# A perceiver block in one kernel: cross-attention start reordered, last self-attention tile put ahead of the scaling, feed-forward weights turned group by group

### What is the reference?

```python
x = x + xattn(ctx, ctx, layernorm(x), lens, lens)   # 16 heads of 16, K and V from 32 x 1601 x 256, masks by length, softmax
x = x + attn(layernorm(x))                          # 64 rows a batch, causal, position bias, softmax, projection, then a layer norm
x = x + ffn(layernorm(x))                           # inner width 768

def act_qdq(x):                                     # one scale from the maximum of the whole tensor
    scale = max(max(abs(x)) / 32767, 1e-12)
    return clip(round(x / scale), -32768, 32767) * scale

def ffn(x):
    x = act_qdq(x)
    up, gate = act_qdq(x @ dq(w_up).T), act_qdq(x @ dq(w_gate).T)
    gate = act_qdq(gate * fixed_qdq_u16(sigmoid(gate)))
    return act_qdq(gate * up) @ dq(w_down).T        # dq: 4-bit weights with one scale for each block of 32
```

### What does the change do?

In cross-attention the high halves of the weights and of the first context move from VectorE to ScalarE and the low half of the first context from GpSimd to VectorE, in two parts, so that keys can start on the first; the query mask of the first chunk stands ahead of that; keys of the first two batches take both their float32 copy and their high half from ScalarE. Idle matmuls are put ahead of the first products. The list `FIRST` is reordered, with the values first; the constant rows of the second stack are copied by DMA from the first and no longer filled by GpSimd. In self-attention ScalarE's centring and second normalisation of earlier tiles are put behind the last tile's probabilities, the weighting of tiles 8 to 13 is in two pieces, and one maximum and two transposes move to a later place. In the feed-forward stage the first eight gate chunks alternate between the two first output tiles; the ten groups of weights are turned one at a time ahead of gate chunks 12 to 21; four up tiles are made integer before the gate's scale is known, and the first gate tile's integers are made by VectorE.

```diff
+START = [("K", 0), ("QH", 0), ("K", 1), ("K", 2), ("K", 3), ("K", 4), ("K", 5), ("K", 6)]
 FIRST = [
...
+    ("V", 0), ("SQ", 1), ("V", 1), ("RW", 1), ("QM", 1), ("V", 2), ("V", 3), ("TN", 1), ("CH", 0), ("RW", 2),
+    ("V", 4), ("QS", 0), ("MX", 0), ("MX", 1), ("QY", 1), ("MX", 2), ("MX", 3), ("TN", 2), ("RW", 3), ("MX", 4),
+    ("MX", 5), ("V", 5), ("MX", 6), ("MX", 7), ("QY", 2), ("MX", 8), ("MX", 9), ("TN", 3), ("MX", 10), ("MX", 11),
+    ("V", 6), ("MX", 12), ("MX", 13), ("QY", 3), ("MX", 14), ("MX", 15), ("K", 0), ("MX", 16), ("MX", 17), ("K", 1),
+    ("MX", 18), ("MX", 19), ("K", 2), ("MX", 20), ("MX", 21), ("K", 3), ("MX", 22), ("MX", 23), ("K", 4), ("MX", 24),
+    ("MX", 25), ("MT", 0), ("K", 5), ("K", 6),
 ]
+EARLY_K = 2
...
+    def ctx_part(n, i):
+
+        return n + 1 if n == 0 and i < 4 else n + 2
...
     def items(b):
 
+        if b == -2:
+            return START
...
-        if kind == "K":
+        if kind == "K" and b + 2 < EARLY_K:
+            need(eng, k_hi, PER["K"] * (b + 2) + i + 1)
+        elif kind == "K":
...
         sp.dma_start(X[:, 0:EARLY, :], x[:, 0:EARLY, :]).then_inc(in_x0, 16)
+        sp.dma_start(W_RAW[1], dram["wq_t"].rearrange("(k p) n -> p k n", p=P)).then_inc(in_wq, 16)
         sp.dma_start(W_RAW[0], dram["wk_t"].rearrange("(k p) n -> p k n", p=P)).then_inc(in_wk, 16)
         load(0)
         sp.dma_start(X[:, EARLY:TILES, :], x[:, EARLY:TILES, :]).then_inc(in_x1, 16)
+        load(1)
         sp.wait_ge(mask_ready, 1)
         sp.dma_start(dram["kmask"], KMH).then_inc(mask_out, 16)
-        load(1)
...
+        sp.dma_start(STK_MEM[1][ROW_M:ROW_MASK, :], STK_MEM[0][ROW_M:ROW_MASK, :]).then_inc(stk_m, 16)
...
+            if n < EARLY_K:
+                pool.wait_ge(k_hi, PER["K"] * n + i + 1)
+                pool.tensor_tensor(K_LO[:, m, lo:hi], k32, K_HI[:, m, lo:hi], ALU.subtract).then_inc(k_lo, 1)
+                return
...
-            pool.wait_ge(ctx_hi, n + 1)
+            pool.wait_ge(ctx_hi, n + 2)
+            if n == 1:
+                pool.wait_ge(qs_ready, 2)
...
-        pool.wait_ge(constant, STK_ONES[0])
+        pool.wait_ge(constant, STK_ONES)
         body(-2)
...
-        pool.memset(STK_MEM[1][ROW_M:ROW_MASK, :].bitcast(F32), ones).then_inc(constant, 1)
-        pool.wait_ge(constant, STK_ONES[1])
-        body(0)
-        pool.wait_ge(k_lo, 3 * PER["K"])
-        pool.memset(QSTK[ROW_M:ROW_MASK, :, CH:ROWS].bitcast(F32), 0.0).then_inc(q_zero, 1)
-        pool.wait_ge(q_zero, 1)
-        for b in range(1, B):
+        for b in range(B):
...
+        def idle(count):
+
+            for _ in range(count):
+                pe.matmul(W_PS[2][:, 0:2 * P], MCOL[:, 0:SQ].bitcast(F16), MCOL[:, :].bitcast(F16), start=True, stop=True)
+
+        pe.wait_ge(constant, 1)
+        idle(18)
+        pe.wait_ge(in_cst, 16 * 4)
         turn(0)
+        idle(10)
         query(0)
...
+        def w_high(raw, hi, landed):
+
+            act.wait_ge(landed, 16)
+            nc.scalar.activation(hi, raw, ACT.Copy, scale=W_SCALE).then_inc(w_hi, 1)
...
+                    if n < EARLY_K:
...
+                        for s, m in enumerate(range(ms.start, ms.stop)):
+                            last = nc.scalar.activation(K_HI[:, m, lo:hi], bank[:, s * LAST:s * LAST + hi - lo], ACT.Identity,
+                                                        bias=BK[:, m:m + 1], scale=1 / W_SCALE)
+                        last.then_inc(k_hi, 1)
+                elif kind == "QH":
+                    query_high(0)
...
+        w_high(W_RAW[1], WQ_HI, in_wq)
+        act.dma_start(TOKI, dram["tok"].broadcast_to([B, LK])).then_inc(in_tok, 16)
+        act.dma_start(W_RAW[2], dram["wv_t"].rearrange("(k p) n -> p k n", p=P)).then_inc(in_wv, 16)
+        act.dma_start(BV[:, :], dram["bv"].rearrange("(a d) -> a d", a=1).broadcast_to([P, D])).then_inc(in_b, 16)
         normal_high(0)
-        query_high(0)
-        act.wait_ge(in_b, 16 * 5)
+        w_high(W_RAW[0], WK_HI[:, :, :], in_wk)
+        act.wait_ge(in_ctx, 16 * KT)
+        for lo, hi in ((0, HALF), (HALF, LK)):
+            nc.scalar.activation(CTX_HI[:, 0, :, lo:hi], CTX[:, :, lo:hi], ACT.Copy).then_inc(ctx_hi, 1)
+        w_high(W_RAW[2], WV_HI[:, :, :], in_wv)
+        act.wait_ge(in_b, 16 * 2)
         body(-2)
...
         early, first = statistics(list(range(EARLY)), in_x0, 0)
-        split_w(W_RAW[1], WQ_HI, WQ_LO, in_wq, 0)
         inverse_deviation(dve, VE[:, early], SD[:, early], RSTD[:, early], VT[:, early], stat, root, 1, first)
         for t in range(EARLY):
             dve.tensor_scalar(XN[:, t % 4, :], X[:, t, :], MV[:, t, 0:1], RSTD[:, t:t + 1],
                               ALU.subtract, ALU.mult).then_inc(xn_ready, 1)
-        split_w(W_RAW[0], WK_HI[:, :, :], WK_LO[:, :, :], in_wk, 3)
-        body(-2)
-        dve.wait_ge(in_cst, 16)
-        dve.wait_ge(in_b, 16 * 5)
-        dve.tensor_copy(LEN[:, :], LENI[:, :]).then_inc(len_step, 1)
-        dve.tensor_scalar(BQ[:, :], BQ[:, :], W_SCALE, None, ALU.mult).then_inc(len_step, 1)
-        dve.tensor_copy(LENP[:, :], LENPI[:, :]).then_inc(len_step, 1)
-        dve.wait_ge(len_step, 3)
+        w_low(W_RAW[1], WQ_HI, WQ_LO, WQ_DONE)
+        dve.wait_ge(in_cst, 16 * 4)
+        dve.tensor_copy(LEN[:, :], LENI[:, :]).then_inc(zeroed, 1)
+        dve.tensor_scalar(BQ[:, :], BQ[:, :], W_SCALE, None, ALU.mult).then_inc(zeroed, 1)
+        dve.tensor_copy(LENP[:, :], LENPI[:, :]).then_inc(zeroed, 1)
+        dve.wait_ge(zeroed, 5)
         query_mask(0, CH, 0)
         normal_low(0)
+        w_low(W_RAW[0], WK_HI[:, :, :], WK_LO[:, :, :], WK_DONE)
+        for h, (lo, hi) in enumerate(((0, HALF), (HALF, LK))):
+            dve.wait_ge(ctx_hi, h + 1)
+            dve.tensor_tensor(CTX_LO[:, 0, :, lo:hi], CTX[:, :, lo:hi], CTX_HI[:, 0, :, lo:hi], ALU.subtract).then_inc(ctx_lo, 1)
         query_rows(0)
+        dve.wait_ge(in_tok, 16)
+        dve.tensor_scalar(KMH, TOKI, LENP[:, 0:1], -MASK, ALU.is_ge, ALU.mult).then_inc(mask_ready, 1)
         dve.wait_ge(q_hi, 1)
         dve.tensor_tensor(XT_LO[:, :, 0:CH], Q32[0], XT_HI[:, :, 0:CH], ALU.subtract).then_inc(q_lo0, 1)
-        dve.wait_ge(in_tok, 16)
-        dve.tensor_scalar(KMH, TOKI, LENP[:, 0:1], -MASK, ALU.is_ge, ALU.mult).then_inc(mask_ready, 1)
-        split_w(W_RAW[2], WV_HI[:, :, :], WV_LO[:, :, :], in_wv, 6)
+        w_low(W_RAW[2], WV_HI[:, :, :], WV_LO[:, :, :], WV_DONE)
         late, first = statistics(list(range(EARLY, TILES)), in_x1, LATE)
         inverse_deviation(dve, VE[:, late], SD[:, late], RSTD[:, late], VT[:, late], stat, root, 2, first)
         dve.scalar_tensor_tensor(NMR[:, late], MV[:, late, 0], -1.0, RSTD[:, late], ALU.mult, ALU.mult).then_inc(stat, 1)
-        query_mask(CH, ROWS, 3)
         for b in range(-1, B):
...
-ENDING = [("XT", 1, 0), ("XT", 1, 1), ("XT", 2, 0), ("XT", 2, 1), ("XT", 3, 0), ("XT", 3, 1)]
+ENDING = [("XT", 0, 0), ("XT", 0, 1), ("XT", 1, 0), ("XT", 1, 1), ("XT", 2, 0), ("XT", 2, 1), ("XT", 3, 0), ("XT", 3, 1)]
...
-WEIGHTED = {13: (0, 4), 14: (4, 8), 17: (8, 13)}
+WEIGHTED = {13: [(0, 4)], 14: [(4, 8)], 17: [(8, 10), (10, 13)]}
...
+            if s == 17:
+                act.wait_ge(sm["chain"], 2 * CHAIN)
+                centred(range(8, 10))
...
-            if s == 16:
-                act.wait_ge(sm["chain"], 2 * CHAIN)
-                centred(range(8, 13))
-                normal_again(range(0, 4))
             if s == 17:
-                normal_again(range(4, 8))
-        setup(ENDING[0])
-        setup(ENDING[1])
+                centred(range(10, 13))
+                normal_again(range(0, 8))
+        for x in ENDING[0:4]:
+            setup(x)
         act.wait_ge(sm["chain"], 3 * CHAIN)
         normal_again(range(8, 13))
-        setup(ENDING[2])
-        setup(ENDING[3])
+        for x in ENDING[4:6]:
+            setup(x)
         act.wait_ge(sm["chain"], 4 * CHAIN)
         normal_again(range(13, 16))
-        setup(ENDING[4])
-        setup(ENDING[5])
+        for x in ENDING[6:8]:
+            setup(x)
 
...
-                maximum(0)
                 add_weighted(2, 8, 13)
         dve.wait_ge(sm["y_stat"], 16 + 13)
         scale_rows(2)
+        maximum(0)
         add_rows(range(*GROUPS[2]))
...
-TURN = {8: 0, 16: 1}
+TURN = {12: (0, 0), 13: (0, 1), 14: (0, 2), 15: (0, 3),
+        16: (1, 0), 17: (1, 1), 18: (1, 2), 19: (1, 3), 20: (1, 4), 21: (1, 5)}
+UP_EARLY = 4
...
+    def place(i):
+
+        return (i % 2, i // 2) if i < 8 else (i // 4, i % 4)
+
     def unit(t, i):
-        return t[:, i // 4, i % 4 * CH:(i % 4 + 1) * CH]
+        f, c = place(i)
...
         for i in range(CHUNKS):
-            if i < 4:
-                pe.wait_ge(sm["xt_lo"], i + 1)
+            if i < 8:
+                pe.wait_ge(sm["xt_lo"], i // 2 + 1)
             if i in TURN:
-                turn_weight(TURN[i])
+                turn_weight(*TURN[i])
...
-        for f in range(FT):
+
+        def up_integer(f):
+
             if f:
```

(141 more changed lines are left out.)

17 lines of the change are left out of this document (6 added, 11 removed), and 7 rows, old and new, of tables (BESIDE, FIRST).

### What does the profiler show before the change?

How to read it: one execution, slowest core, us unless ns; L and a number is a source line. 1 busy time by engine, 2 the same in 40 slices (tenths; PEclk the granted TensorE clock), 3 DMA queues, 4 the chain that set the end, 5 groups by cost and what they waited for, 6 DMA issues and landing times. The chain is left out here.

```text
span 1580.8 us, 55267 instructions
## 1 busy us (share of the span) xinstructions
PE 1389.4 (88%) x24351; PEld 989.7 (63%) x24351; DVE 1061.8 (67%) x1681; ACT 881.5 (56%) x1195; POOL 789.2 (50%) x560
## 2 busy tenths in 40 slices
PE   4679999999999999999999999999997687459408
PEld 2457777777777777777777777777775355324107
DVE  7756666666666666666666666666664867785984
ACT  1445655665656565665556565656565565425742
POOL 4566555555655555555555555555530798420000
PEclk9899999999999999999999999999999898769859
DMA  4564444544444444444444444444421421010001
GB/s 150 145 137 137 107 107 110 128 120 120 117 127 132 107 107 116 121 124 122 114 136 121 107 107 120 124 124 114 117 65 53 131 54 27 1 41 0 1 0 54
DMA packets 90495, 155.97 MB, mean 99 GB/s; under 512 B 16704, under 2 KB 55496, under 8 KB 90256
## 3 DMA queue, kind: packets, MB, share of 16 engines
q1 hardware_dynamic: 88256, 150.92, 36.6%
q10 hardware_dynamic: 2000, 1.51, 0.4%
HBM read 60.95 MB, written 2.20 MB: 40 GB/s over the span
## 5 line engine op out<-in xcount | busy, mean ns | idle before, releaser
L645 DVE TENSOR_REDUCE MXP<-W_PS 128x1 f32<-128x512 f32 x768 | 510.7, 688 | 339.8 <-PE W_PS L456 338.7
L540 ACT ACTIVATE PR<-S_PS 128x1024 f32<-128x1024 f32 (+1 forms) x416 | 409.0, 1030 | 144.8 <-PE S_PS L404 142.8
L350 POOL TENSOR_TENSOR K_HI<-K,MCOL 128x512 f16<-128x512 f32 (+1 forms) x224 | 215.2, 961 | 282.8 <-ACT K L548 282.8
L356 POOL TENSOR_TENSOR CTX_LO<-CTX,CTX_HI 128x3202 f16<-128x3202 f32 x32 | 194.1, 6067 | 190.9 <-DVE CTX_HI L623 190.9
L456 PE MATMUL W_PS<-STK,QS 105*128 105x512 f16 (+1 forms) x1024 | 279.9, 336 | 10.1 <-POOL STK L377 6.1
L548 ACT ACTIVATE K<-W_PS,BK 128x512 f32<-128x512 f32 (+1 forms) x256 | 148.3, 593 | 175.9 <-PE W_PS L430 157.1
L404 PE MATMUL S_PS<-QS,STK 105*128 105x128 f16 (+1 forms) x3328 | 238.9, 220 | 4.2 <-ACT PR L540 2.9
L352 POOL TENSOR_TENSOR K_LO<-K,K_HI 128x512 f16<-128x512 f32 (+1 forms) x224 | 232.0, 1036 | 17.6
L404 PEld LDWEIGHTS S_PS<-QS,STK 105*128 105x128 f16 (+1 forms) x3328 | 210.4, 99 | 48.2 <-ACT PR L540 3.8
L439 PE MATMUL W_PS<-WV_HI,CTX_HI 128*128 128x256 f16 (+1 forms) x832 | 228.0, 274 | 2.8 <-ACT K L548 2.6
L439 PE MATMUL W_PS<-WV_HI,CTX_LO 128*128 128x256 f16 (+1 forms) x832 | 227.4, 273 | 0.0
(11 more groups left out here) (243 smaller groups left out, 1593.5 us busy)
## 6 DMA issues: line engine op xcount, KB each, us to landing
CTX<-in_ctx_t SPq DMA_DIRECT2D x64, 800.5 KB, 5.8
STK<-K_HI SPq DMA_DIRECT2D x256, 128.0 KB, 2.5
STK<-K_HI SPq DMA_DIRECT2D x256, 72.1 KB, 2.1
STK<-K_LO SPq DMA_DIRECT2D x128, 128.0 KB, 2.6
STK<-K_LO SPq DMA_DIRECT2D x128, 72.1 KB, 2.1
QSTK<-STK SPq DMA_DIRECT2D x12, 192.0 KB
SQS<-QK_HI SPq DMA_DIRECT2D x32, 64.0 KB, 2.2
X<-in_x SPq DMA_DIRECT2D x1, 1536.0 KB, 16.3
```

What stands on the lines that cost most here:

```text
L350: pool.tensor_tensor(K_HI[:, m, lo:hi], k32, zero, ALU.add).then_inc(k_hi, 1)
L356: pool.tensor_tensor(CTX_LO[:, u, :, :], CTX[:, :, :], CTX_HI[:, u, :, :], ALU.subtract).then_inc(ctx_lo, 1)
L540: nc.scalar.activation(PR[0:m, (NT * b + i) % PR_RING, :], S_PS[par][0:m, :], ACT.Exp).then_inc(p_sb, 1)
L645: dve.tensor_reduce(MXP[:, j, at:at + 1], bank[:, :], AX.X, ALU.max).then_inc(mx_done, 1)
```

### How long did it take before?

| what | before |
|---|---|
| time, median of 3 runs | 1581.92 us (1581.59 to 1583.39) |
| profiled execution, its time | 1582.63 us |
| profiled execution, its span | 1580.8 us |
| PE busy (TensorE matmul) | 1389.4 us (88%) |
| DVE busy (VectorE) | 1061.8 us (67%) |
| ACT busy (ScalarE) | 881.5 us (56%) |
| POOL busy (GpSimd) | 789.2 us (50%) |

### What did the forecast say?

The prediction saw engines waiting for one another in four places, no engine at its limit. Savings of 14 + 4 + 9.5 + 4 = 31.5 us, all on the path, gave 1550.4 us, range 1543 to 1558.

### Did it help?

Change in run time: -1.7%.

| | before | after |
|---|---|---|
| time, median | 1582.19 us (1581.59 to 1583.39, 4 runs) | 1554.37 us (1553.21 to 1557.54, 4 runs) |
| profiled execution, its time | 1582.63 us | 1557.54 us |
| profiled execution, its span | 1580.8 us | 1555.7 us |

The ratio after to before is 0.9826 (95% interval 0.9809 to 0.9843): the change makes the kernel 27.8 us faster. The profiled execution of the changed kernel is the slowest of its four, so the two traces show 25.1 us of difference and not 27.8.

What follows compares the result with a forecast made beforehand.

Steps and rivals of the forecast that it cites:

- Start of cross-attention: Query chain and first key group wait for VectorE; keys start near 17, 12 us earlier, batch 1 maxima restart 14 us earlier.
- The failing step: Start of cross-attention: 5 of the 14 us at batch 1's restart come from the constant rows' memset leaving GpSimd.
- End of self-attention: Last tiles' outputs reach VectorE late because ScalarE normalises nine tiles first; reordering gives 4 us in all.
- The last tile's place ahead of the scaling: End of self-attention: last tile ahead, with the weighting in two pieces, shortens the chain by some 5 us.
- The mis-sized term: End of self-attention: one maximum moved into the chain gives back about 1 us.
- Gate chunks: Feed-forward: TensorE works while the up weights' low halves are not ready; 9.5 us with both terms.
- The turning one group at a time: Feed-forward: turned singly from chunk 12, TensorE goes through chunks 8 to 13 in the gap, 6 x 1.30 = 7.8 us.
- The alternating first chunks: Feed-forward: starting both gate halves on the first slices gives about 2 us.
- Product of gate and up: Feed-forward: VectorE waits 5.26 us for ScalarE's integers; four up tiles first and first gate tile on VectorE give 4 us.
- The strongest way to the other side: Earlier loads, stacks and reordered first batch collide; first stage loses 20 us, kernel takes 1584 us; slower given 0.02.

### Why the prediction held for the whole and not in every term

The forecast was 1550.4 us (1543 to 1558), 31.5 us less; the median is 1554.37 us, 27.8 us less. The main cause of the gain is that idle time left four places on the path, while TensorE's busy time stayed (1393.6 us for 1389.4). In the two profiled executions the places gave 6.76 us (cross-attention), 5.78 us (self-attention), 8.53 us (gate chunks) and 4.03 us (product of gate and up), and the two other stretches stayed within 0.01 us. The largest single piece that was taken out by itself is the turning of the weights: with them turned in one piece again, the gate phase took 55.47 us for 47.99, and the kernel 1562.48 us for 1554.37.

- **Start of cross-attention, forecast 14 us: too large, with one wrong step.** The failing step is that 5 of the 14 us would come from the memset of the second stack's constant rows leaving GpSimd. With that memset alone exchanged for the DMA copy in the kernel before, the maxima of batch 1 restarted at 101.78 for 101.85, so the exchange is worth nothing. The memset was the last thing that the restart waited for, but only by 2.9 us: it ended at 100.97, and the first key copies had landed at 98.1. The copy took the 2.9 us back: SyncE's first key issue behind it took 3.19 us for 0.66, and the same key copies landed at 101.0. The forecast put no price on the copy in SyncE's queue. The rest of the step was right: the query mask fell from 6.70 us to 0.69, and the first key product came at 18.65 for 28.88, 10.2 us earlier where 12 were forecast. That left 9 us for the restart, and it came 10.0 us earlier in the profiled execution and 12.5 us earlier in two other kernels with the same cross-attention. The restart hangs on the last query chunk and on the DMA chain behind it: from the start of the second query stack to the restart it is 22.8 us in five kernels, while that start lies between 65.11 and 70.55.
- **How much of the start reaches the end.** In the profiled execution only 6.76 us do. A steady batch takes 35.47 us in both kernels, and the last batch's maxima end 9.25 us earlier (1183.76 for 1193.01). The other 2.5 us go in the last batch, at TensorE's half clock. In two other kernels with the same cross-attention the last batch's maxima ended at 1181.06 and 1181.14 and the whole stage 9.4 and 10.8 us earlier than before. With the old cross-attention alone put back the kernel stood 18.4 us below the one before (15.0 to 21.7), which leaves 9.4 us of the 27.8 to the start and excludes neither 6.8 nor 10.8. The forecast had no term for what differs between executions of the same code, some 4 us in this stage.
- **End of self-attention, forecast 4 us: right in mechanism, too small.** The tail, from the end of the second chain of reciprocal roots (for the layer norms) to the feed-forward stage, takes 23.32 us for 28.53, 5.2 us less. The last tile's place ahead of the scaling was forecast at some 5 us and is 5.27: with ScalarE's order alone put back the tail took 28.59 us. The mis-sized term is the moved maximum, forecast to give back about 1 us. It did lengthen the stretch from the third chain to the fourth by 1.13 us (8.07 us for 6.94), but it had stood on the path in its old place too, and left the stretch before that shorter by as much (16.4 us for 17.52 with ScalarE's order put back), so it cost nothing. The other 0.57 of the stage's 5.78 us lies ahead of the tail; its cause isn't shown.
- **Gate chunks, forecast 9.5 us: nearly right.** The turning one group at a time was forecast at 7.8 us and is 7.48: with all groups turned at once again the phase took 55.47 us for 47.99. The alternating first chunks were forecast at 2 us; at most 1.05 us is left for them. (The two terms add to 9.8 us and were put at 9.5; the phase gave 8.53.) TensorE went through chunks 8 to 13 while the weights weren't ready, as forecast, and then waited 5.93 us.
- **Product of gate and up, forecast 4 us: right.** 4.03 us; VectorE's wait of 5.26 us gave way to its own conversion of 1.28 us. This is read from the two traces; no run put this part back alone.

The strongest way to the other side was that earlier loads, stacks and the reordered first batch collide (1584 us). It didn't come: the restart moved earlier by 10.0 us. That the sum came out within 4 us of the measured gain is partly luck, as two errors at the restart cancel in part: the memset's 5 us were not there, and the earlier start gave 10.0 to 12.5 us where the forecast left 9 for it.

### What carries over to other kernels?

Cut the two traces at instructions that both have, and sum stretch by stretch: two stretches that the change leaves alone agreed within 0.01 us, where the timed ratio has an interval of 5 us. Then look at the same stretch in a third execution of the same code: cross-attention differed by 4 us there, so its share is known only to that. An instruction that ends just ahead of a restart is worth only the time to the next thing that the restart waits for (2.9 us here, not the 5.43 us that it takes), and what replaces it has a price in its own queue; in the changed kernel that is an estimated 3 us (0.69 us for the copy's issue and 3.20 - 0.66 us for the first key issue behind it) for a next change that fills the rows another way, which no run tried. Where preparation is short of being ready, let the engine do the work that doesn't need it, and put its own small steps in one at a time: six chunks of 1.30 us filled the wait for the weights.

### What did the runs show of the hardware?

The same instructions of the last batch of cross-attention ran at the full granted clock in one execution and at half in another. Windows of the kernel before and of the changed kernel, 4.0 and 4.2 us behind the last batch's maximum (columns: window, length, busy time and count of PE, PEld, DVE, ACT and POOL, granted clock, DMA share, GB/s):

```profile
1197.00:1202.00 5.00, 4.33 (x144) 3.73 (x145) 1.92 (x5) 4.11 (x5) 0.00 (x0) 1.00 0.02 3
```

```profile
1188.00:1193.00 5.00, 5.00 (x119) 4.53 (x118) 1.92 (x5) 2.78 (x3) 0.00 (x0) 0.56 0.01 3
```

A granted clock of 0.56 is mostly the level of 1.2 GHz, 1.00 that of 2.4. In the second window TensorE is busy the whole time with fewer matmuls, and from the batch's maximum to the last output copy it takes 20.97 us for 18.48. Before it fell, TensorE had waited 1.52 us for a maximum, been busy for 1.3 us and waited 0.31 us again, in both kernels alike. Two other kernels with the changed start took 19.52 and 21.05 us there, the one with the earlier query chunk 18.48. By the Trainium skill, page "TensorE: Matmul & The Clock Gate", section "What's actually happening", a gate sets that clock by how busy the array has lately been. The fall behind the waits agrees with it; what let the kernel before keep the full clock behind the same waits isn't shown.

The second surprise is the size of the wait between VectorE and GpSimd: one mask took 6.70 us when it was issued 0.09 us after a GpSimd subtraction of 6.24 us, and 0.69 us with GpSimd idle.

The third is what one DMA copy does to the queue behind it: in the kernel before, with only the copy of 200.1 KB of constant rows put in SyncE's queue, the second copy behind it took 3.19 us to issue for 0.66, and in the changed kernel it took 3.20 us. Why it holds the queue isn't shown.
